# Expert weights requested in the order in which their buffers come free, and the shared expert split around the blocks

## The edit

Weights: the queue asked, for each block, for gate-up and then down. Now it asks for the gate-up weights of block b+1 and then the down weights of block b. Shared expert: two row tiles run ahead of the blocks and two behind, so the shared weights are loaded a second time at the end. Router: all four first gate-up splits stand ahead of the router's copies on ScalarE; the choice has fewer VectorE instructions; ranks and places come after the first shared tile instead of after the second. The gather has a semaphore of its own for each of its 16 parts, and waits until the staging buffers, which it reuses, are free.

```diff
+FIRST = 2
+LOADS = BLOCKS + 1 + (FIRST < TM)
...
-        link(nc.vector.memset(chosen[:], 0.0))
...
             link(nc.vector.tensor_tensor(mine, first[:], by_token(best), ALU.is_equal))
-            link(nc.vector.tensor_tensor(chosen[:], chosen[:], mine, ALU.add))
-            if j < TOP - 1:
-                link(nc.vector.tensor_scalar(first[:], mine, -3.0e38, None, ALU.mult))
-                link(nc.vector.tensor_tensor(left[:], left[:], first[:], ALU.add))
+            link(nc.vector.scalar_tensor_tensor(out=left[:], in0=mine, scalar=-3.0e38, in1=left[:], op0=ALU.mult, op1=ALU.add))
+        link(nc.vector.tensor_scalar(chosen[:], left[:], -1.0e38, None, ALU.is_lt))
...
+        def block_of(i):
+            return i - FIRST if FIRST <= i < FIRST + BLOCKS else None
+        def tile_of(i):
+            return i if i < FIRST else i - BLOCKS
         def load_of(i):
-            return max(0, i - TM + 1)
+            return min(max(0, i - FIRST + 1), BLOCKS + 1)
...
                 sp.wait_ge(r["table_ready"], 2)
-                with sp.Fori(0, BLOCKS) as b:
+                which = sp.value_load(r["expert"][0:1, 0:1], min_val=0, max_val=E - 1)
+                for q in range(GP):
+                    sp.wait_ge(lo_gu[q], 1)
+                    load_gu(q, which).then_inc(in_gu[q], 16)
+                with sp.Fori(0, BLOCKS - 1) as b:
+                    which = sp.value_load(r["expert"][0:1, bass.ds(b + 1, 1)], min_val=0, max_val=E - 1)
+                    skip = dict(cond=sp.value_load(r["fresh"][0:1, bass.ds(b + 1, 1)], min_val=0, max_val=1))
+                    for q in range(GP):
+                        sp.wait_ge(lo_gu[q], b + 2)
+                        load_gu(q, which).then_inc(in_gu[q], 16)
                     which = sp.value_load(r["expert"][0:1, bass.ds(b, 1)], min_val=0, max_val=E - 1)
                     skip = dict(cond=sp.value_load(r["fresh"][0:1, bass.ds(b, 1)], min_val=0, max_val=1))
-                    for q in range(GP):
-                        sp.wait_ge(lo_gu[q], b + 1)
-                        load_gu(q, which).then_inc(in_gu[q], 16)
                     for j in range(IK):
                         sp.wait_ge(lo_dn[j], b + 1)
                         load_dn(j, which).then_inc(in_dn[j], 16)
+                skip = {}
+                if FIRST < TM:
+                    for q in range(GP):
+                        sp.wait_ge(lo_gu[q], BLOCKS + 1)
+                        load_gu(q, E).then_inc(in_gu[q], 16)
...
                 r["split"](act)
-                for q in range(2):
+                for q in range(GP):
                     split_gu(0, q)
                 r["copies"](act)
                 r["scores"](act)
-                for q in range(2, GP):
-                    split_gu(0, q)
...
-                    if i == 2:
-                        r["places"](dve)
...
                         nc.vector.tensor_tensor(h_f[:], up[i % 2][:], silu[:], ALU.mult).then_inc(h_ready, 1)
+                    if i == 0:
+                        r["places"](dve)
...
-                    if i == 1:
+                    if i == 0:
                         r["ranks"](pe)
```

More of the change, by code:

```diff
@@ L1595 @@
 BLOCKS = TOK * TOP // P + E * (P - 1) // P
-LOADS = BLOCKS + 1
+FIRST = 2
+LOADS = BLOCKS + 1 + (FIRST < TM)
 ROUNDS = TM + BLOCKS
@@ L1819, in experts, with tiles_until, is_round, begins_load @@
         y_banked, y_shared, y_copied, x_done, stored = sem("y_banked"), sem("y_shared"), sem("y_copied"), sem("x_done"), sem("stored")
-        in_y = [sem(f"in_y{i}") for i in range(TM)]
+        in_y = [sem(f"in_y{i}") for i in range(TOP * TM)]
         x = keep["x"]
         r = router(nc, io, keep, ctx, y[0], y[1], x_bank)
+        def block_of(i):
+            return i - FIRST if FIRST <= i < FIRST + BLOCKS else None
+        def tile_of(i):
+            return i if i < FIRST else i - BLOCKS
         def load_of(i):
-            return max(0, i - TM + 1)
+            return min(max(0, i - FIRST + 1), BLOCKS + 1)
+        def tiles_until(i):
+            return min(i + 1, FIRST) + max(0, i + 1 - FIRST - BLOCKS)
+        def is_round(i):
+            return 0 <= i < ROUNDS
+        def begins_load(i):
+            return is_round(i) and i > 0 and load_of(i) != load_of(i - 1)
+        def ends_load(i):
+            return i == ROUNDS - 1 or load_of(i) != load_of(i + 1)
+        def banked_until(i):
+            return sum(1 for n in range(i + 1) if not ends_load(n))
         with nc.Block() as block:
@@ L1855, in _ @@
                         load_dn(j, which).then_inc(in_dn[j], 16)
+                skip = {}
[3 more added lines that the diff above has]
+                        load_gu(q, E).then_inc(in_gu[q], 16)
+                which = sp.value_load(r["expert"][0:1, BLOCKS - 1:BLOCKS], min_val=0, max_val=E - 1)
+                skip = dict(cond=sp.value_load(r["fresh"][0:1, BLOCKS - 1:BLOCKS], min_val=0, max_val=1))
+                for j in range(IK):
+                    sp.wait_ge(lo_dn[j], BLOCKS)
+                    load_dn(j, which).then_inc(in_dn[j], 16)
+                skip = {}
+                if FIRST < TM:
+                    for j in range(IK):
+                        sp.wait_ge(lo_dn[j], BLOCKS + 1)
+                        load_dn(j, E).then_inc(in_dn[j], 16)
                 for m in range(TM):
@@ L1888, in _ @@
                         load_x(b + AHEAD)
+                for q in range(GP):
+                    pool.wait_ge(lo_gu[q], LOADS)
+                for j in range(IK):
+                    pool.wait_ge(lo_dn[j], LOADS)
                 for b in range(2):
@@ L1896, in _ @@
                         nc.gpsimd.indirect_dma_start(gathered[n % len(gathered)], None, keep["ys_dram"],
-                                                     bass.IndirectOffsetOnAxis(ap=r["place"][:, j * TM + m:j * TM + m + 1], axis=0)).then_inc(in_y[m], 16)
+                                                     bass.IndirectOffsetOnAxis(ap=r["place"][:, j * TM + m:j * TM + m + 1], axis=0)).then_inc(in_y[n], 16)
             @block.scalar
@@ L1912, in split_dn @@
                         else:
-                            act.wait_ge(y_banked, l + TM - 1)
+                            act.wait_ge(y_banked, l + FIRST - 1)
                     nc.scalar.activation(dn_hi[:, j, :], dn_raw[j], ACT.Copy).then_inc(hi_dn[j], 1)
@@ L1920, in copy_y @@
                 def copy_y(b):
-                    act.wait_ge(y_banked, TM + b + 1)
+                    act.wait_ge(y_banked, FIRST + b + 1)
                     if b >= 2:
@@ L1936, in _ @@
                 for i in range(ROUNDS + 2):
-                    if i - 2 >= TM:
-                        copy_y(i - 2 - TM)
-                    if TM <= i - 1 < ROUNDS:
+                    if i >= 2 and block_of(i - 2) is not None:
+                        copy_y(block_of(i - 2))
+                    if begins_load(i - 1):
                         for j in range(IK):
                             split_dn(load_of(i - 1), j)
-                    more = TM <= i + 1 < ROUNDS
-                    if more:
+                    more = block_of(i + 1) is not None
+                    if begins_load(i + 1):
                         split_gu(load_of(i + 1), 0)
                         split_gu(load_of(i + 1), 1)
-                        rows_high(i + 1 - TM, 0)
+                    if more:
+                        rows_high(block_of(i + 1), 0)
                     if 0 <= i - 1 < ROUNDS:
@@ L1949, in _ @@
                         nc.scalar.activation(ht_hi[:, :, :].rearrange("p k n -> p (k n)"), h_bank[:], ACT.Copy).then_inc(ht_hi_ready, 1)
-                    if more:
+                    if begins_load(i + 1):
                         split_gu(load_of(i + 1), 2)
                         split_gu(load_of(i + 1), 3)
-                        rows_high(i + 1 - TM, 1)
+                    if more:
+                        rows_high(block_of(i + 1), 1)
                     if i < ROUNDS:
-                        if i < TM - 1:
-                            act.wait_ge(gu_banked, i + 1)
+                        if not ends_load(i):
+                            act.wait_ge(gu_banked, banked_until(i))
                         else:
@@ L1978, in rows_low, with add_shared @@
                     nc.vector.tensor_tensor(bx_lo[:, cols], x_bank[:], bx_hi[:, cols].bitcast(F32), ALU.subtract).then_inc(x_lo, 1)
-                def add_shared(m):
-                    dve.wait_ge(y_banked, m + 1)
+                def add_shared(i):
+                    m = tile_of(i)
+                    dve.wait_ge(y_banked, i + 1)
                     for h in range(2):
@@ L1992, in _ @@
                 for i in range(ROUNDS + 2):
-                    if 0 <= i - 2 < TM:
+                    if is_round(i - 2) and block_of(i - 2) is None:
                         add_shared(i - 2)
-                    if TM <= i - 1 < ROUNDS:
+                    if begins_load(i - 1):
                         for j in range(IK):
```

(43 more changed lines are left out.)

## What the kernel has to compute

```python
scores = sigmoid(x @ router_w.T)                     # 16 experts
_, topk_idx = top_k(scores + e_bias, 4)
topk_w = scores at topk_idx, divided by their sum
for each expert:  y = silu(x @ gate.T) * (x @ up.T) @ down.T     # inner width 384
                  routed += combine[:, expert] * y
shared = silu(x @ shared_gate.T) * (x @ shared_up.T) @ shared_down.T
out = x + routed + shared
```

## Where the time went without the edit

| what | value |
|---|---|
| time, median of 3 | 3113.57 us (3111.37 to 3115.3) |
| profiled execution: its time | 3114.36 us |
| profiled execution: span of the records | 3112.6 us |
| mean granted TensorE clock | 0.914 |
| TensorE matmul busy, whole span | 2616.8 us (84%) |
| VectorE busy, whole span | 1612.7 us (52%) |
| ScalarE busy, whole span | 1476.6 us (47%) |
| expert stage, from the router's first load to the end | about 2253 to 3112.6 us |

### Its profile

The page is one execution under the profiler, slowest core; times in us unless marked ns, Lnnn a source line. Parts: engine busy times, 40 slices in busy tenths (PEclk is TensorE's granted clock), DMA queues, the critical chain, the costliest instruction groups (busy, mean ns, idle before and its releaser), DMA issues. The chain is left out here.

```text
span 3112.6 us, 35218 instructions
## 1 busy us (share of the span) xinstructions
PE 2616.8 (84%) x13333; PEld 1793.4 (58%) x13333; DVE 1612.7 (52%) x1608; ACT 1476.6 (47%) x2201; POOL 269.8 (9%) x172
## 2 busy tenths in 40 slices
PE   6479999999997999999999997878767566566783
PEld 4357777777774444444444445655556565555672
DVE  4553323323323676776677675457445455455654
ACT  2232222222223878777877872256124444444552
POOL 0201221222212000000000000000020000000002
PEclk9779999999998999999999998989888887887886
DMA  3134444454445455533333331362043545544214
GB/s 142 63 129 148 150 156 155 151 163 151 158 147 195 135 195 187 166 120 121 118 119 119 112 95 61 115 156 54 25 191 123 198 171 185 204 158 166 75 48 155
DMA packets 187898, 426.58 MB, mean 137 GB/s; under 512 B 19408, under 2 KB 86608, under 8 KB 185168
## 3 DMA queue, kind: packets, MB, share of 16 engines
q1 hardware_dynamic: 173296, 374.64, 36.6%
q0 software_dynamic: 13536, 49.29, 4.3%
q10 hardware_dynamic: 912, 0.53, 0.1%
HBM read 341.04 MB, written 154.14 MB: 159 GB/s over the span
## 5 line engine op out<-in xcount | busy, mean ns | idle before, releaser
L905 ACT ACTIVATE a_e<-a_score,guard,rstd_all 128x512 f32<-128x512 f32 x1024 | 712.5, 777 | 201.4 <-PE a_score L990 201.4
L1004 PE MATMUL a_acc<-a_e,a_v_in 128*64 128x512 f32 x2048 | 495.4, 605 | 0.0
L990 PE MATMUL a_score<-a_q,a_k_in 64*128 64x512 f32 x3072 | 426.7, 410 | 17.7 <-DMA a_k_in<-k_scratch 17.7
L990 PEld LDWEIGHTS a_score<-a_q,a_k_in 64*128 64x128 f32 x3072 | 270.4, 185 | 271.2 <-ACT a_e L905 206.0
L635 ACT ACTIVATE sums<-c_kp,bias_k 128x512 fp32r<-128x512 f32 x128 | 88.1, 688 | 532.6 <-PE c_kp L767 532.6
L925 DVE TENSOR_TENSOR x_now<-x_now,a_e 128x2048 f32<-128x2048 f32 x120 | 274.6, 2290 | 121.9 <-ACT a_e L905 121.9
L925 DVE TENSOR_TENSOR a_e_more<-a_e_more,a_e 128x2048 f32<-128x2048 f32 x120 | 274.4, 2289 | 115.0 <-ACT a_e L905 114.9
L691 DVE SCALAR_TENSOR_TENSOR sums<-c_kp,bias_k,sums 128x512 fp32r<-128x512 f32 x128 | 96.1, 750 | 407.1 <-ACT x_now L638 407.1
L1004 PEld LDWEIGHTS a_acc<-a_e,a_v_in 128*64 128x64 f32 x2048 | 125.1, 136 | 239.3 <-issue 167.6
L2058 PE MATMUL f_x_bank<-identity,sums 128*128 128x128 f32 x248 | 50.5, 341 | 245.8 <-DVE f_bx_lo L1978 220.4
L611 POOL TENSOR_TENSOR rstd_all<-c_var,c_power 128x64 f32<-128x64 f32 x16 | 168.8, 10548 | 616.7 <-DVE c_var L714 616.7
(11 more groups left out here) (348 smaller groups left out, 4388.1 us busy)
## 6 DMA issues: line engine op xcount, KB each, us to landing
k_scratch<-sums SPq DMA_DIRECT2D x128, 512.0 KB, 2.7
a_k_in<-k_scratch SPq DMA_DIRECT2D x128, 512.0 KB, 3.4
q_t<-in_gate_up_dram SPq DMA_DIRECT2D x64, 768.0 KB, 5.4
w_raw_next<-in_gate_up_dram SPq DMA_DIRECT2D x64, 768.0 KB
w_raw_next<-in_down_dram SPq DMA_DIRECT2D x96, 512.0 KB
vc_scratch<-w_raw_next SPq DMA_DIRECT2D x64, 512.0 KB, 4.2
a_v_in<-vc_scratch SPq DMA_DIRECT2D x128, 256.0 KB, 2.7
c_raw<-in_ctx_t_dram SPq DMA_DIRECT2D x16, 1024.0 KB
```

The lines of the kernel that those rows point to most:

```text
L905: nc.scalar.activation(e[:, b, j, i, :], score[j][t % BANKS][:], ACT.Exp, bias=keep["guard"][:, 2 * p + j, masked:masked + 1], scale=keep[ ...
L990: last = nc.tensor.matmul(score[j][t % BANKS][:], k_in[rows, b, kh, i * P:(i + 1) * P], q[rows, p % 2, part, :], start=(a == 0), stop=(a = ...
L1004: last = nc.tensor.matmul(acc[p % 2][rows, :], v_in[:, b, i, rows], e[:, g % 2, j, i, :], start=(chunk == 0 and i == 0), stop=(chunk == ST ...
```

## A guess before measuring

The prediction saw no full engine in the expert blocks, each round being a ring of waits; -82.5 + 6 - 20 + 14, about -83 us, gave 3031 us, range 3012 to 3056.

## Measured

Change in run time: -8.9%.

| what | before | after |
|---|---|---|
| time, median | 3113.51 us | 2834.48 us (2834.10 to 2836.64) |
| ratio after to before | | 0.9106, 95% interval 0.909 to 0.9121 |
| profiled execution: time, span | 3114.36, 3112.6 us | 2834.10, 2832.3 us |
| mean granted TensorE clock | 0.914 | 0.953 |

The account below looks back on a forecast made before the run.

Parts of the forecast that it names:

- the floor of a round: Expert block rounds: fetching rounds would become like the six that fetch no weights, 20.47 us each.
- the excess of the fetching rounds: 23 expert block rounds of 24.1 us that fetch weights: asking a whole round earlier removes 82.5 us.
- The remaining waits for weights: Expert block rounds: 6 us left for waits that remain after the earlier requests.
- 14 us of transfer: A fetching round moves 5.78 MB; at up to 421 GB/s about 14 us of transfer fit in 20.5 us.
- The front: Router to scatter: ranks and places behind the first shared tile and an earlier choice of experts start the scatter about 20 us earlier.
- The end: Last two block rounds lose their short lengths with shared tiles behind them, costing about 20 and 14.5, so 14 us more.
- hide under the store and gather of the last rows: After the blocks: the shared tiles themselves were to be hidden there, with no term of their own in the sum.

## Afterwards

### Why the prediction was wrong, with the right direction and a third of the size

**The step that failed: the floor of a round.** The prediction took the six rounds that fetch no weights, 20.47 us each, as what a fetching round would become, and so allowed the order of the requests only the excess of the fetching rounds, 82.5 us. But the rounds without transfers stood in the same wait, and with it at a low clock. The request for a block's gate-up weights came, in the queue's program, after the down requests of the block before, and those wait for the down split of the very round that needs the gate-up weights. A skipped transfer saves the bytes, not the place in the queue: its signal still comes last. With the new order all rounds take 14.45 us.

**The main cause of the measured outcome is the order of the requests.** With only the order changed in the kernel before, the time went from 3113.75 to 2847.13 us, 266.6 of the 279 us. With only the order put back in the changed kernel it was 3107.09 us.

**What the order is worth, in three parts,** by a ladder of runs:

| kernel | time | difference | what the difference is |
|---|---|---|---|
| before | 3113.75 us | | |
| old order, weights of all later blocks not transferred | 3030.19 us | -83.6 | transfer time in the round |
| the same, TensorE kept busy with matmuls that nobody reads | 2975.01 us | -55.2 | TensorE's low clock |
| new order, all transfers made | 2847.13 us | -127.9 | mostly the wait for the queue, and the high half of the split that followed it |

The 29 rounds from the down product of the last shared tile in front to that of the 29th block take 676.1, 590.7, 531.5 and 417.5 us in the four kernels, so by the rounds alone the parts are 85, 59 and 114 us. The other 14 us of the last step lie mostly ahead of these rounds: about 6 in the last rounds of the shared tiles, which the added matmuls had lengthened, and 5 in the first block's rows, which come sooner.

The first part is the 82.5 us that the prediction saw. The second: in the old order TensorE sat idle for 4.5 us of a round without transfers, the granted clock of the block rounds was 0.83, between the levels of 1.2 and 2.4 GHz, and a down product took 5.80 us where it takes 4.15 us at full clock. When matmuls whose results nobody reads filled that idle time, the clock was 1.00 and the round went from 20.5 to 18.4 us. The Trainium skill, "TensorE: Matmul & The Clock Gate", section "Part 1: The HAM clock gate", puts it so: "the default state is throttled, and activity releases the throttle"; this run agrees, 0.83 to 1.00 with 20 more matmuls a round. The third: 3.82 us a round between the end of the down split and the start of the gate-up split on VectorE, of which the queue's program takes 2.2 and ScalarE's half of the split 1.5 us; with the new order VectorE runs from one into the other.

**The remaining waits for weights, forecast at 6 us, were none.** The forecast reckoned that 14 us of transfer fit a round of 20.5 us. They also fit 14.45 us: in one round transfers ran at 373 GB/s, 0.97 of the DMA engines' time, and the chain of waits of the 27 rounds of 14.45 us has no transfer in it.

**The front, where an earlier scatter was forecast to give 20 us, gave 27.** The scatter of the rows begins 22.6 us earlier, as forecast within 3 us, 2.3 of them because the stage itself began earlier in this execution. The rest came from the order as well: from the start of the scatter to the landing of the first block's rows it is 40.2 to 41.1 us in the four kernels with the old order, and 35.8 to 37.0 us in the three with the new one, which asks for the first block's down weights later. The transfers beside the scatter show what that saves, first in the kernel before (2301.94 to 2338.67 us), then with the new order alone (2302.69 to 2335.06 us):

```profile
DMA packets 3313, 13.12 MB, mean 357 GB/s; under 512 B 368, under 2 KB 368, under 8 KB 3312
```
```profile
DMA packets 2881, 11.54 MB, mean 357 GB/s; under 512 B 320, under 2 KB 320, under 8 KB 2880
```

At the same rate 1.58 MB less, the size of three down requests, make 4.4 us.

**The end, where two shared tiles behind the blocks were forecast to cost 14 us, cost 7 to 10,** from another place. With all four shared tiles in front and the rest of the change kept the kernel took 2827.64 us, against 2834.48. The forecast put the cost into the last two block rounds, which are short when nothing follows them, and nothing into the stretch behind. With rounds of 14.45 us there was little left to lose: from the first row turn of the first block to the end of the last block's down product it is 471.0 us with two tiles behind and 468.0 us with none. But the two tiles do not hide under the store and gather of the last rows, because the additions of the gathered rows wait for them: the stretch behind the last block's down product is 46.2 us with two tiles behind, 39.7 with none, and was 40.9 in the kernel before. With the order of the requests put back, the same two stretches are 9.7 and 5.3 us longer than in the kernel before, 15 us together: there the forecast's 14 us holds in sum, though not in its place.

### What to carry to other kernels

A round that fetches nothing is no floor for a round that fetches, if a skipped request still waits its turn. Follow the chain of waits through one such round before you subtract, and look for the issuing queue in it. One queue with blocking waits should ask in the order in which buffers come free. Where a wait leaves TensorE idle in each round, price it with the clock too: compare the same product's duration there and in a stretch at full clock.

### What the runs showed of the hardware

- More matmuls made the kernel faster: 540 of 128x384 over 27 rounds brought the granted clock from 0.83 to 1.00 and these rounds from 553 to 496 us.
- TensorE was granted the low clock for part of each round although it was busy for 96.1 of 123 us (0.78) in the stretch of the kernel before without transfers of weights. In one of its rounds 4.5 us of idle time stood ahead of the slow products, the granted clock was 0.50 for 3.1 us after 2998.90, and 1.00 from 3004.00 on.
- A skipped transfer is not free: between the end of the down split and the signal of the skipped gate-up request the queue's program took 2.2 us of a round of the kernel before, with the last of three down requests, two register reads and the gate-up request in it and no weights to move.
